# A gated cross-attention block with a quantised MLP: new order of the head, of the first barrier and of its integers, and a third buffer for the down steps

**Profiler page.** The page is one execution under the profiler, slowest core; times in us unless marked ns, Lnnn a source line. Parts: engine busy times, 40 slices in busy tenths (PEclk is TensorE's granted clock), DMA queues, the critical chain, the costliest instruction groups (busy, mean ns, idle before and its releaser), DMA issues.

```text
span 114.7 us, 1828 instructions
## 1 busy us (share of the span) xinstructions
PE 103.8 (91%) x612; PEld 80.0 (70%) x612; DVE 86.2 (75%) x216; ACT 69.9 (61%) x129; POOL 49.3 (43%) x77
## 2 busy tenths in 40 slices
PE   5999797999999999999999669999999799879960
PEld 2488586988889888898999468444443498657740
DVE  0083454897998969768669968869999997888992
ACT  0403008567864576746887866599888861999600
POOL 7106050254270815424074384036687632198810
PEclk9999999999999999999999999999999999999997
DMA  3998999995000000000000000000000000023455
GB/s 78 362 358 216 390 419 425 412 411 230 0 0 0 3 0 0 6 0 0 0 3 0 0 0 9 0 0 0 0 0 0 6 0 0 0 91 127 161 174 183
DMA packets 5513, 11.65 MB, mean 102 GB/s; under 512 B 640, under 2 KB 2688, under 8 KB 5504
## 3 DMA queue, kind: packets, MB, share of 16 engines
q1 hardware_dynamic: 4784, 10.49, 24.8%
q10 hardware_dynamic: 720, 1.05, 2.7%
HBM read 9.44 MB, written 2.10 MB: 101 GB/s over the span
## 4 chain that ended last, share of the span: by engine, by line
PE 58%; DVE 20%; POOL 8%; ACT 8%; issue 4%; DVEq 0%; POOLq 0%; ACTq 0%
PE ps L455 12%; PE ps L433 12%; PE ps L481 9%; DVE hmax L1096 8%; POOL hq L414 4%; DVE shared L1091 3%; PE ps L682 3%; PE ps L423 3%; PE ps L491 2%; PE ps L502 2%; PE ps L635 2%; PE ps L493 2%; PE ps L492 2%; POOL shared L401 2%; PE ps L545 2%
## 5 line engine op out<-in xcount | busy, mean ns | idle before, releaser
L635 PE MATMUL ps<-xq,wguT 128*128 128x512 bf16 x80 | 17.4, 379 | 0.2 <-DVE xq L1064 0.2
L353 POOL TENSOR_TENSOR rstd<-var,minus_half 128x2 f32<-128x2 f32 x8 | 5.5, 693 | 25.5 <-DVE var L922 25.5
L401 POOL TENSOR_TENSOR shared<-up_sb,silu 128x1024 f32<-128x1024 f32 x5 | 11.8, 2363 | 10.0 <-ACT up_sb L830 10.0
L455 PE MATMUL ps<-shared,a_sb 128*128 128x256 f32 x64 | 15.1, 380 | 0.0
L433 PE MATMUL ps<-wvT,shared 128*128 128x256 f32 x56 | 14.6, 407 | 0.0
L635 PEld LDWEIGHTS ps<-xq,wguT 128*128 128x128 bf16 x80 | 7.7, 98 | 9.6 <-issue 0.7
L1096 DVE TENSOR_REDUCE hmax<-shared 128x1 f32<-128x2048 f32 (+1 forms) x6 | 12.7, 2108 | 0.6
L433 PEld LDWEIGHTS ps<-wvT,shared 128*128 128x128 f32 x56 | 11.3, 208 | 2.3 <-DMA shared<-in_xc 0.7
L825 ACT ACTIVATE silu<-ps,gu_scale 128x1024 f32<-128x1024 f32 x10 | 11.1, 1114 | 2.8 <-PE ps L635 2.8
L455 PEld LDWEIGHTS ps<-shared,a_sb 128*128 128x128 f32 x64 | 11.6, 191 | 1.3
L481 PE MATMUL ps<-uT,shared 128*128 128x256 f32 (+1 forms) x64 | 12.0, 330 | 0.6 <-DVE uT L881 0.6
(11 more groups left out here) (136 smaller groups left out, 204.4 us busy)
## 6 DMA issues: line engine op xcount, KB each, us to landing
shared<-in_xc SPq DMA_DIRECT2D x6, 512.0 KB, 10.2
out<-xs SPq DMA_DIRECT2D x7, 256.0 KB, 2.2
xs<-in_x SPq DMA_DIRECT2D x3, 512.0 KB, 8.4
shared<-in_wgu SPq DMA_DIRECT2D x3, 512.0 KB, 7.8
shared<-in_xc SPq DMA_DIRECT2D x3, 256.0 KB, 4.5
wd<-in_wd SPq DMA_DIRECT2D x1, 768.0 KB, 10.4
wvT<-in_wvT ACTq DMA_DIRECT2D x1, 256.0 KB, 3.8
wq_sb<-in_wq ACTq DMA_DIRECT2D x1, 256.0 KB, 4.8
```

What stands on the lines that cost most here:

```text
L401: nc.gpsimd.tensor_tensor(hid[:, 2 * i + 1, :], up_sb[i % 2][:], silu1[i % 2][:], ALU.mult).then_inc(hid_done[1], 1)
L455: last = nc.tensor.matmul(query_bank(b, f), a_sb[:, e, f * P:(f + 1) * P], xT(b)[:, e, :], start=(e == 0), stop=(e == KT - 1))
L635: last = nc.tensor.matmul(bank(4 * half + 2 * g + c), wguT[:, i, g, k, :], xq[:, k, col:col + CH], start=(k == 0), stop=(k == KT - 1))
```

**Timings so far.**

- time, median of 3 runs: 116.38 us (116.06 to 116.4)
- the profiled execution: its own time: 116.56 us
- its span in the trace: 114.7 us
- granted TensorE clock, mean: 0.993
- busy: PE, PEld, DVE, ACT, POOL: 91%, 70%, 75%, 61%, 43%
- chain that ended last: PE, DVE, POOL, ACT, issue: 58%, 20%, 8%, 8%, 4%

**Reference program.**

```python
# x, ctx: (8, 256, 256) f32; Wq, Wk, Wv: (256, 256); w_gate, w_up: (704, 256); w_down: (256, 704)
qh = layernorm(x) @ Wq.T; kh = ctx @ Wk.T; vh = ctx @ Wv.T
scores = where(causal, einsum('bqh,bkh->bqk', qh, kh) / sqrt(256), -inf)
probs = softmax(scores, axis=1)                      # over the queries
x = x + tanh(g_xattn) * einsum('bqk,bkh->bqh', probs, vh)

def act_fake_quant(x, clip):                         # one scale for the whole tensor
    scale = sigmoid(clip) * max(abs(x)) / 127
    return clip(round(x / scale), -128, 127) * scale
# weights: the same with one scale for each row, without the sigmoid
xq = act_fake_quant(layernorm(x), clip_x)
h = act_fake_quant(silu(xq @ wq(w_gate).T) * (xq @ wq(w_up).T), clip_down)
return x + tanh(g_ffn) * (h @ wq(w_down).T)
```

**Change tried.** In the head the loads are reordered (Wk and Wq first), the product of the centred Wq and Wk is made ahead of the values, in two banks and copied in two parts, and batch 1's values move behind the query projection of batch 1. Both first deviations are spread ahead of the first scores. GpSimd adds the epsilon of every second layer norm, where VectorE did before. At the first barrier batch 6 goes the way that batch 7 went: ScalarE writes the negative deviations, VectorE reduces their absolute maximum, and one instruction multiplies by the inverse deviations and takes the maximum over everything. The transposes of batch 6 move behind the spread of the maximum, and ScalarE makes the integers of batches 6 and 7 from the banks of their transposes, where GpSimd made those of batch 6. In the down steps the integers and their clipped form have three buffers in place of two, and GpSimd makes 4 of the 11 slots of the third step's integers. Warm-up products go from 8 to 10 at the start and from 6 to 9 ahead of the first maximum, and from 7 to 5 at the first barrier; the second barrier keeps its 7.

The diff, without declarations of semaphores and plain renamings:

```diff
 OUT_PAIRS = 3
+HQ_BUFS = 3
 QMAX = 127.0
...
-WARM_AT_START = 8
-WARM_BEFORE_MAX = 6
-WARM_AT_BARRIER = 7
+WARM_AT_START = 10
+WARM_BEFORE_MAX = 9
+WARM_AT_BARRIER = 5
+WARM_AT_BARRIER2 = 7
 WARM_BEFORE_MAX2 = 15
...
 SECOND_ACT_SLOTS = 7
+THIRD_ACT_SLOTS = 7
...
             return ps[:, n, :].rearrange("p (t d) -> p t d", t=2)
+
+        def inverse2(b):
+
+            return rstd2[:, b] if b < LAST - 1 else xfactor[:, B - 2 + QT * (b - B + 2):B - 2 + QT * (b - B + 3)]
...
+            sp.dma_start(wk_sb[:], wk_in).then_inc(wk_here, 16)
+            sp.dma_start(xT(0), xc_in[0, :, 1]).then_inc(xT_here[0], 16)
             sp.dma_start(ctxT(0), xc_in[0, :, 0]).then_inc(c_here[0], 16)
-            sp.dma_start(wk_sb[:], wk_in).then_inc(wk_here, 16)
+            load_x(1)
+            sp.dma_start(xT(1), xc_in[1, :, 1]).then_inc(xT_here[1], 16)
             sp.dma_start(ctxT(1), xc_in[1, :, 0]).then_inc(c_here[1], 16)
             sp.wait_ge(wv_here, 16)
-            load_x(1)
-            sp.dma_start(xT(1), xc_in[1, :, 1]).then_inc(xT_here[1], 16)
-            sp.wait_ge(xT_here[0], 16)
             load_x(2)
...
             def inverse_deviation2(b):
+                pool.wait_ge(mv2_done, b + 1 if b < LAST else B + 1)
+                nc.gpsimd.tensor_scalar(var2[:, b], mv2[:, b, :, 1], LN_EPS, 1.0, ALU.add, ALU.mult).then_inc(
+                    var2_done, 1)
                 pool.wait_ge(var2_done, b + 1)
-                nc.gpsimd.tensor_tensor(rstd2[:, b], var2[:, b], minus_half[:], ALU.pow).then_inc(rstd2_done, 1)
+                if b == LAST - 1:
+                    pool.wait_ge(factors_set, 1)
+                nc.gpsimd.tensor_tensor(inverse2(b), var2[:, b], minus_half[:], ALU.pow).then_inc(rstd2_done, 1)
...
                     inverse_deviation1(b + 3)
-            inverse_deviation2(LAST)
-            pool.wait_ge(rstd2_done, B)
-            pool.wait_ge(neg_dev_done, QT)
-            pool.wait_ge(tr2_done, LAST - 1)
-            for t in range(QT):
-                last = nc.gpsimd.tensor_scalar(xn2[LAST % 2][:, t, :], neg_dev[:, t, :], rstd2[:, LAST, t:t + 1], -1.0,
-                                               ALU.mult, ALU.mult)
-            last.then_inc(xn2_ready, 1)
+            for b in (LAST - 1, LAST):
+                inverse_deviation2(b)
+            for b in (LAST - 1, LAST):
+                pool.wait_ge(rstd2_done, b + 1)
+                pool.wait_ge(neg_dev_done, QT * (b - LAST + 2))
+                pool.wait_ge(tr2_done, b - 1)
+                for t in range(QT):
+                    last = nc.gpsimd.tensor_scalar(xn2[b % 2][:, t, :], neg_dev[:, QT * (b - LAST + 1) + t, :],
+                                                   inverse2(b)[:, t:t + 1], -1.0, ALU.mult, ALU.mult)
+                last.then_inc(xn2_ready, 1)
...
                                     act_scale[:, 0:1], 1.0, ALU.mult, ALU.mult).then_inc(gu_scale_done, 1)
-
-            pool.wait_ge(act_inv_done, 1)
-            pool.wait_ge(xn2T_ready, LAST)
-            nc.gpsimd.tensor_scalar(xq_i16[:, :, 3 * CH:LAST * S], xn2T[:, :, 3 * CH:LAST * S], act_inv[:, 0:1], 1.0,
-                                    ALU.mult, ALU.mult).then_inc(xq_int_pool, 1)
...
+            pool.wait_ge(act_inv_done, 2)
+            nc.gpsimd.tensor_scalar(hq_i16[2][:, THIRD_ACT_SLOTS:, :], hid[:, THIRD_ACT_SLOTS:, 2 * P:3 * P],
+                                    act_inv[:, 1:2], 1.0, ALU.mult, ALU.mult).then_inc(hq_int_pool, 1)
+            pool.wait_ge(hq_int_pool, 1)
+
             for c in range(2, STEPS):
                 pool.wait_ge(hq_int_act, c + 2)
-                pool.wait_ge(down_done, 2 * (c - 2) + 2)
-
-                nc.gpsimd.tensor_scalar(hq[c % 2][:], hq_i16[c % 2][:], QMAX, -QMAX - 1, ALU.min, ALU.max).then_inc(
+                if c >= HQ_BUFS:
+                    pool.wait_ge(down_done, 2 * (c - HQ_BUFS) + 2)
+
+                nc.gpsimd.tensor_scalar(hq[c % HQ_BUFS][:], hq_i16[c % HQ_BUFS][:], QMAX, -QMAX - 1, ALU.min, ALU.max).then_inc(
                     hq_clipped, 1)
...
             warm_up(WARM_AT_START, AT)
+            pe.wait_ge(wk_here, 16)
+            for h in range(KT):
+                pe.wait_ge(wq_c_ready, h + 1)
+                for e, bk in enumerate((X2, AT)):
+                    last = nc.tensor.matmul(bank(bk)[:, 0:D], wq_c[:, h, e * P:(e + 1) * P], wk_sb[:, h, :],
+                                            start=(h == 0), stop=(h == KT - 1))
+                    if h == KT - 1:
+                        last.then_inc(a_mm, 1)
             pe.wait_ge(c_here[0], 16)
             pe.wait_ge(wv_here, 16)
-            values(0)
-            pe.wait_ge(c_here[1], 16)
-            values_tile(1, 0)
-            pe.wait_ge(wk_here, 16)
-            pe.wait_ge(wq_c_ready, 1)
-            for e in range(KT):
-                for h in range(KT):
-                    last = nc.tensor.matmul(bank2(X2)[:, e, :], wq_c[:, h, e * P:(e + 1) * P], wk_sb[:, h, :],
-                                            start=(h == 0), stop=(h == KT - 1))
-            last.then_inc(a_mm, 1)
-            pe.wait_ge(consts, 4)
-            spread_deviation(0)
-            values_tile(1, 1).then_inc(v_done, 1)
-            pe.wait_ge(a_ready, 1)
-            project_queries(0)
+            values_tile(0, 0)
+            pe.wait_ge(xT_here[0], 16)
+            for f in range(KT):
+                for e in range(KT):
+                    pe.wait_ge(a_ready, e + 1)
+                    last = nc.tensor.matmul(query_bank(0, f), a_sb[:, e, f * P:(f + 1) * P], xT(0)[:, e, :],
+                                            start=(e == 0), stop=(e == KT - 1))
+                last.then_inc(u_done, 1)
+                if f == 0:
+                    pe.wait_ge(consts, 4)
+                    spread_deviation(0)
+            values_tile(0, 1).then_inc(v_done, 1)
+            spread_deviation(1)
             for b in range(LAST - 1):
-                if b == 0:
-                    pe.wait_ge(uT_ready, KT)
                 scores(b)
...
                 if b == 0:
-                    spread_deviation(1)
+                    pe.wait_ge(c_here[1], 16)
+                    values(1)
                 values(b + 2)
...
                 attn_done, 1)
-            transposes2(LAST - 1)
             pe.wait_ge(x1_done, LAST)
...
             spread_max(0, AT)
-            pe.wait_ge(xn2_ready, B)
+            pe.wait_ge(xn2T_ready, LAST - 1)
             pe.wait_ge(wguT_ready, 2)
-            for e in range(KT):
-                for t in range(QT):
-                    last = nc.tensor.transpose(bank2(WT)[:, e, t * P:(t + 1) * P],
-                                               xn2[p][:, t, e * P:(e + 1) * P], ident[:])
-            last.then_inc(tr2_done, 1)
+            for b, bk in ((LAST - 1, X2), (LAST, WT)):
+                pe.wait_ge(xn2_ready, b + 1)
+                for e in range(KT):
+                    for t in range(QT):
+                        last = nc.tensor.transpose(bank2(bk)[:, e, t * P:(t + 1) * P],
+                                                   xn2[b % 2][:, t, e * P:(e + 1) * P], ident[:])
+                last.then_inc(tr2_done, 1)
             pe.wait_ge(x1_out, QT)
...
         def _(act):
-            act.dma_start(wvT[:], wvT_in).then_inc(wv_here, 16)
             act.dma_start(wq_sb[:], wq_in).then_inc(wq_here, 16)
             act.dma_start(xs[:, 0:QT, :], x[:, 0:QT, :]).then_inc(x_here[0], 16)
-            act.dma_start(xT(0), xc_in[0, :, 1]).then_inc(xT_here[0], 16)
+            act.dma_start(wvT[:], wvT_in).then_inc(wv_here, 16)
             act.dma_start(scalars[:], scalars_in).then_inc(scalars_here, 16)
...
-            act.wait_ge(a_mm, 1)
-            nc.scalar.activation(a_sb[:], bank2(X2), ACT.Copy, scale=SCORE_SCALE).then_inc(a_ready, 1)
+            for e, bk in enumerate((X2, AT)):
+                act.wait_ge(a_mm, e + 1)
+                nc.scalar.activation(a_sb[:, e, :], bank(bk)[:, 0:D], ACT.Copy, scale=SCORE_SCALE).then_inc(a_ready, 1)
             deviation_out(0)
+            deviation_out(1)
             act.wait_ge(scalars_here, 16)
...
             nc.scalar.activation(exp_clip[:], scalars[:, 2:4], ACT.Exp, scale=-1.0).then_inc(exp_clip_done, 1)
-            deviation_out(1)
...
             nc.scalar.activation(silu0[:, 0:1], scalars[:, 0:1], ACT.Silu).then_inc(silu_loaded, 1)
+            act.wait_ge(mv2_done, LAST)
+            for t in range(QT):
+                nc.scalar.activation(neg_dev[:, t, :], xs[:, NT - 2 * QT + t, :], ACT.Identity,
+                                     bias=mv2[:, LAST - 1, t, 0:1], scale=-1.0).then_inc(neg_dev_done, 1)
             for t, bk in enumerate((RB, SC)):
                 act.wait_ge(mv2_done, LAST + t + 1)
-                nc.scalar.activation(neg_dev[:, t, :], bank(bk)[:, 0:D], ACT.Identity, bias=mv2[:, LAST, t, 0:1],
+                nc.scalar.activation(neg_dev[:, QT + t, :], bank(bk)[:, 0:D], ACT.Identity, bias=mv2[:, LAST, t, 0:1],
```

(111 more changed lines are left out.)

**After the run.** Faster: a run takes 2.5% less time than it did.

The changed kernel took 113.34 us (median of 4 runs, 112.98 to 113.61) against 116.39 us of the kernel before (median of 4), a ratio of 0.9745 with a 95% interval of 0.9705 to 0.9785. It is 3.05 us faster; 113.3 was forecast. The profiled execution took 113.61 us and its span is 111.8 us against 114.7.

The account below looks back on a forecast made before the run. TensorE was taken to bound the attention stage, a chain through VectorE and ScalarE the other two places. Terms 1.4 + 1.2 + 0.7 = 3.3 us, of which 3.1 kept: 113.3 us, range 112.5 to 114.6.

Parts of the forecast that it names:

- The head: Head: scores near 11.5 us by the new order, first attention product near 18.5 in place of 19.96; 1.4 us saved.
- the hole of 0.8 us: Ahead of the attention: goes, since ScalarE no longer holds the first exponentials for batch 1's deviation.
- The two further warm-up products: At the start: cost 0.9 us and end near 5.8, just when the centred weight should be ready.
- The first barrier: First barrier: keep-warm products end by about 66.9, maximum near 67.7 in place of 68.02, integers about 1.2 us earlier.
- The down steps: Down steps: third buffer removes GpSimd's wait, third conversion 0.5 us shorter, last clip 0.6 us earlier; worth 0.7 us.
- the pace-setter: Down steps: ScalarE sets the pace once the third buffer is there; its steps take 1.49 us each before.
- The strongest way to be slower: Head and barrier: reordered loads land late, head stalls by 3 us, barrier's gain shrinks to 1 us; 117.7 us.

**Why the prediction came true, and where its steps were off.**

The measured 3.05 us is the sum of three parts in stretches of their own, and the forecast had all three. In the head 1.1 us came from an idle stretch ahead of the first attention product that closed, because ScalarE no longer holds the first exponentials for batch 1's deviation. At the first barrier 1.0 us came from the maximum, which is ready earlier and spread at once. In the down steps 0.8 us came from waits of VectorE between its scalings, which are gone. These are differences of the two profiled executions, 2.90 us of span. Each part put alone into the kernel before gave 1.29, 1.01 and 0.88 us (medians of the executions in which the granted clock did not fall at the first barrier). That is 3.18 together, 0.13 more than the whole change, and single executions of one kernel differ by more.

The forecast's terms added up to 3.3 us, and it kept 3.1 without a reason for the missing 0.2. The profiles show 2.9 in the same three stretches. So the three mechanisms were seen, but that the total came within 0.05 us owes something to luck.

**The head (forecast 1.4 us, measured 1.1 in the profiles and 1.29 alone): the size nearly right, the reason half wrong.** The forecast saw two things: product and queries would run without gaps behind the new order of loads and bring the first scores to 11.5 us (13.90 before), and the hole of 0.8 us ahead of the first attention product would close. The scores came at 12.37. The two further warm-up products did not take 0.9 us: all ten ended at 5.33 and not near 5.8, and TensorE waited 0.7 us for the centred weight, until 6.04. The value weights, third on ScalarE's queue, landed only at 8.10 (6.47 us after their issue), and the first value tile, after a wait, took 1.10 us where such four products take 0.86. More important, the new order was worth little or nothing. With only the spread of batch 1's deviation moved ahead of the first scores, loads and products as before, the kernel took 1.04 us less, against 1.29 with the whole new head. In its profile batch 7's scores start at 58.39, where kernels with the whole new head have 58.16 to 58.62 and those with the old one 59.33 to 59.74. TensorE had been almost without gaps in the head already. Work that moves from ahead of the scores to behind them (1.73 us of values) leaves the sum as it was; what counts is idle time, and the largest piece was 0.8 us in front of the attention, held open by one copy on ScalarE that waited for TensorE.

**The first barrier (forecast 1.2 us, measured 1.0): the term was mis-sized because of a queue.** The inverse scale was ready 9.95 us after the start of batch 7's scores before, and 8.74 after, 1.21 us less, as forecast. In the traces this is made up of three things: the maximum was ready 0.67 us earlier (the forecast had 0.3), 0.76 us went because its spread no longer waited for keep-warm products, and 0.23 us came back, since the products that spread it took 0.47 us after an idle stretch in place of 0.24. The first clipped integers even came 1.69 us earlier, but the first MLP product only 0.81 us and the first SiLU 1.02. The forecast took the start of the integers for the start of the MLP. Between them stood TensorE's own order: batch 7's transposes, which waited for GpSimd until 67.58, and five keep-warm products until 69.40, 0.97 us after the first clip. With one such product in place of five the first SiLU came 0.60 us earlier and the kernel took 112.77 us.

A second thing at the barrier was not forecast: VectorE's two conversions of 512 elements took 0.91 us, where they took 1.32 before with GpSimd converting beside them. With five keep-warm products in the way the trace shows nothing gained by it, as the products end 0.97 us after the first clip; with one, TensorE waits for these integers.

**The down steps (forecast 0.7 us, measured 0.77): the size right, the pace-setter wrong.** The forecast let ScalarE set the pace and the last clip end 0.6 us earlier. The last clip did end 0.76 us earlier, counted from the second inverse scale, but not at ScalarE's pace: ScalarE's last conversion ended at 104.58, GpSimd's last clip at 106.51. GpSimd takes 1.43 us for each clip and VectorE 1.44 us for each step's scaling and adding, both without a wait. From the third step on a step's product is there some 0.03 us before VectorE is free for it, so the two tie. VectorE's waits, 1.09 us in all before, are gone; its first scaling starts 0.29 us later. Both parts of the change count: with three buffers but ScalarE making all integers of the third step, the stretch took 15.24 us, against 15.67 before and 14.90 with GpSimd's part. That is 0.43 us from the buffer and 0.34 more from the part. GpSimd's part also costs: VectorE's conversion beside it takes 0.83 us in place of 0.47, and its first scaling starts 3.52 us after the start of the second reciprocal in place of 3.23.

**The strongest way to be slower**, as forecast, was a stall of 3 us on loads in the head with a barrier gain of only 1 us. The stall was there, but TensorE waited some 0.7 us for the centred weight and 0.2 for the value weights and not 3. The barrier gain was indeed 1 us.

**What to carry to other kernels.**

When work is reordered on an engine that is almost never idle, count the idle time that is removed and not how much earlier one marker comes: one moved line that freed ScalarE's exponentials gave 1.04 us, the whole rebuilt head 1.29. Behind a barrier, follow each engine's own queue to the first useful instruction; filler products there can end after the data have come (0.97 us here), while those in the idle stretch ahead of it kept the clock up here (no fall in 16 executions with them, four in six without). A helper engine's share is to be priced with what it does to its neighbour: beside GpSimd's conversion VectorE's took 0.83 us in place of 0.47.

**What the runs showed of the hardware.**

**The granted clock at the barrier.** Ahead of batch 6's transposes and the keep-warm products the kernel before leaves TensorE idle for 1.93 us:

```profile
66.93 0.66 PE L502 MATMUL ps<-ident,xn 128*128 128x128 f32 x4 [1.93 <-POOL xn L361]
```

In the profiled execution of the kernel before the clock stayed; in that of the kernel before with the new head alone, so with the same barrier and 1.95 us idle, it fell. The windows of that one (stretch, length, busy time and instructions of PE, PEld, DVE, ACT and POOL, granted clock, DMA share and GB/s):

```profile
63.40:65.30 1.90, 0.02 (x1) 0.00 (x0) 1.66 (x7) 1.52 (x4) 1.80 (x5) 1.00 0.00 0
65.30:67.30 2.00, 1.94 (x15) 1.94 (x16) 1.03 (x3) 1.04 (x3) 1.61 (x4) 0.87 0.00 0
67.30:69.30 2.00, 2.00 (x12) 2.00 (x11) 0.98 (x4) 0.52 (x1) 0.66 (x2) 0.50 0.03 8
69.30:71.20 1.90, 1.90 (x14) 1.84 (x14) 1.90 (x6) 1.39 (x3) 0.53 (x1) 0.77 0.01 4
71.20:76.00 4.80, 4.80 (x24) 2.16 (x22) 3.63 (x5) 3.27 (x4) 0.00 (x0) 1.00 0.00 0
```

In the runs of the experiments, 13 of 40 executions of the kernel before had it, and 20 of 36 of three kernels that keep its barrier (the new head alone, its one moved line, the down steps alone); with nine keep-warm products in the idle stretch (0.49 us of idleness left) none of 16 (the changed kernel, the barrier alone, one product behind) had it, and without them (2.49 us idle) four of six. Why the same idle stretch brings it in one execution and not in another these runs don't show. The Trainium skill, "TensorE: Matmul & The Clock Gate", Part 1 on the clock gate, says that the hardware sets the clock by how busy TensorE has recently been, with half rate as the lower level; the 0.50 above agrees.

**VectorE beside GpSimd.** At two places the same VectorE conversion from f32 to int16 ran with and without a GpSimd conversion beside it: 1.32 against 0.91 us for two of 512 elements at the barrier, 0.83 against 0.47 us for one of 512 in the down steps. The Trainium skill, "SBUF — State Buffer", in "SBUF: two separate sides", says that GpSimd and some VectorE instructions (those in a two-port mode, for one) share a pair of ports that one instruction holds for its whole length while the other waits. The trace agrees in so far as VectorE's work grew, by 0.36 to 0.41 us in each place, and its conversion ended 0.27 to 0.28 us after GpSimd's both times (96.86 after 96.59, 71.03 after 70.75). That fits a wait for GpSimd's end better than a slower pace, but no run tests it. GpSimd's conversion took 0.91 to 0.93 us, and no run has it without VectorE's beside it; which of the two held the ports when, no run here shows.
